# Layer 1's inverse width transform in 16 groups, two column quarters tripled by TensorE and two spread by six DMAs, in a two-layer Fourier convolution

## What was changed

S is made in 16 groups in place of 8. A group of the first eight puts quarter 0 three times on partitions 0 to 95 and quarter 3 once on partitions 96 to 127; one of the second eight does the same with quarter 1 and quarter 2. ScalarE writes the high part through a per-row mask that is 1 on the rows that need a low part (32 to 63) and on rows 96 to 127 and 0 elsewhere; VectorE subtracts it in place into S16, so that rows 0 to 31 and 64 to 95 become the rounded (high) values and rows 32 to 63 the low ones. Quarters 0 and 1 then need no DMA. Quarters 3 and 2, each held once, are spread by three DMAs each, six in all. Groups 8 to 11 are made before the first height product, groups 12 to 15 after the eighth; SyncE issues the DMAs of quarter 3 first, those of quarter 2 between the reload and the second store. The first third-row split moves from ScalarE to GpSimd, and VectorE turns its eighth tile after the first eight splits of S in place of ahead of them.

```diff
--- before.py
+++ after.py
@@ -119,7 +119,7 @@
 
     mask = np.zeros((P, MASKS))
     mask[33:66, 1] = 1
-    mask[31:62, 2] = 1
+    mask[32:64, 2] = mask[96:, 2] = 1
     mask[np.arange(P), 4 + np.arange(P) // 32] = 1
     mask[0:C, 8] = mask[C:, 9] = 1
     for layer in range(2):
@@ -1174,9 +1174,11 @@
                     return c.enter_context(nc.semaphore(f"{name}_2"))
 
                 BR, OU, LAG = 8, 3, 4
+
+                COMPACT, SPREAD_AT = (3, 2), (0, 10)
                 QUARTER = W // 4 * C
                 S16 = sb("S16", [P, W, C], F16)
-                high16, low16 = (sb(name, [P, W // 4, C], F16) for name in ("S_high", "S_low"))
+                Sh = sb("S_high", [P, 2, W // 4, C], F16)
                 Q16, Qf = rows_room[0:3 * R2, 0:C * KR].rearrange("p (c k) -> p c k", c=C), rows32(KR)
                 Wq = Wskip[:, :].rearrange("p (k c) -> p k c", c=C)
                 done = [*parts_of(xts_flat, 2, UNIT), rows_flat[:, 0:UNIT]]
@@ -1185,11 +1187,18 @@
                 stored = [sem(f"out_stored{s}") for s in range(OU)]
                 high, low, third = sem("rows_high"), sem("rows_low"), sem("third_rows")
                 s_ready, sh_ready, s_done = sem("s_ready"), sem("s_high_ready"), sem("s_done")
-                s_in = [sem(f"s_quarter_in{a}") for a in range(4)]
+                s_in = {a: sem(f"s_quarter_in{a}") for a in COMPACT}
                 z_ready, out_act, out_dve = sem("sum_ready"), sem("out_by_act"), sem("out_by_dve")
                 UC = NCH // UNITS
                 SB = CH // (W // 4)
-
+                PASSES = C // SB
+
+                def s_needed(g):
+
+                    return PASSES * (1 + g // (NCH // 4))
+
+                def s_bank(n):
+                    return (n if n < PASSES else UC + n % UC if n < PASSES + UC else n % UC)
 
                 def by_dve(g):
                     return g // UC >= UNITS // 2 and g % UC == 1 or g == NCH - 1
@@ -1211,21 +1220,29 @@
                     return to, Rp[g % BR][:, :].rearrange("p (n h) -> p n h", h=32)
 
 
-                def s_of(rows, n):
-
-                    return rows[:, :, SB * n:SB * n + SB]
+                def s_of(n):
+
+                    q, o = n // PASSES, SB * (n % PASSES)
+                    return S16[:, W // 4 * q:W // 4 * q + W // 4, o:o + SB], Sh[:, q, :, o:o + SB]
 
                 def s_sums(n):
 
-                    return Rp[n][:, :].rearrange("p (o w) -> p w o", o=SB)
+                    return Rp[s_bank(n)][:, :].rearrange("p (o w) -> p w o", o=SB)
                 block = c.enter_context(nc.Block())
 
                 @block.sync
                 def _(sp):
-                    def spread(a, copy, rows):
-
-                        sp.dma_start(S16[R2 * copy:R2 * copy + R2].rearrange("p w c -> p (w c)")[:, QUARTER * a:QUARTER * a + QUARTER],
-                                     rows[R2 * a:R2 * a + R2].rearrange("p w c -> p (w c)")).then_inc(s_in[a], 16)
+                    def spread(q):
+
+                        to = [S16[R2 * copy:R2 * copy + R2].rearrange("p w c -> p (w c)")[:, QUARTER * COMPACT[q]:QUARTER * COMPACT[q] + QUARTER]
+                              for copy in range(3)]
+                        high = Sh[3 * R2:, q].rearrange("p w c -> p (w c)")
+                        sp.wait_ge(sh_ready, PASSES * (q + 1))
+                        sp.dma_start(to[0], high).then_inc(s_in[COMPACT[q]], 16)
+                        sp.dma_start(to[2], high).then_inc(s_in[COMPACT[q]], 16)
+                        sp.wait_ge(s_done, PASSES * (q + 1))
+                        sp.dma_start(to[1], S16[3 * R2:].rearrange("p w c -> p (w c)")[:, QUARTER * q:QUARTER * q + QUARTER])\
+                            .then_inc(s_in[COMPACT[q]], 16)
 
                     def load(st):
 
@@ -1240,15 +1257,9 @@
                             wait_out(sp, g)
                         sp.dma_start(to, done[u % OU]).then_inc(stored[u % OU], 16)
 
-                    sp.wait_ge(sh_ready, C // SB)
-                    for a in (0, 1, 3, 2):
-                        spread(a, 0, high16)
-                        spread(a, 2, high16)
-                        if a == 0:
-                            sp.wait_ge(s_done, C // SB)
-                        spread(a, 1, low16)
                     todo = [(SCH * (SLOT1.index(SLOT1[st]) + 1), load, st) for st in range(SLOTS, MSTEPS)]
                     todo += [(UC * (u + 1) + 3, store, u) for u in range(UNITS)]
+                    todo += [(SPREAD_AT[q], spread, q) for q in range(2)]
                     for _, transfer, i in sorted(todo, key=lambda item: item[0]):
                         transfer(i)
                     for s in range(OU):
@@ -1260,8 +1271,9 @@
 
                         for u in range(SB):
                             for a in range(4):
-                                last = nc.tensor.matmul(Rp[n][R2 * a:R2 * a + R2, W // 4 * u:W // 4 * u + W // 4],
-                                                        Q16[:, SB * n + u, :], D16[:, W // 4 * a:W // 4 * a + W // 4],
+                                from_ = W // 4 * (n // PASSES if a < 3 else COMPACT[n // PASSES])
+                                last = nc.tensor.matmul(Rp[s_bank(n)][R2 * a:R2 * a + R2, W // 4 * u:W // 4 * u + W // 4],
+                                                        Q16[:, SB * (n % PASSES) + u, :], D16[:, from_:from_ + W // 4],
                                                         start=u == 0, stop=u == SB - 1)
                         return last
 
@@ -1290,65 +1302,91 @@
                                                     start=first and wp == 0, stop=not first and wp == 7)
                         return last
 
-                    for n in range(C // SB):
+                    for n in range(PASSES):
                         pe.wait_ge(low, SB * n // 16 + 1)
                         pe.wait_ge(third, SB * n // 16 + 1)
                         s_products(n).then_inc(s_ready, 1)
-                    for u in range(2):
-                        pe.wait_ge(s_done, UC * (u + 1))
-                        pe.wait_ge(turned_tiles, UC * (u + 1))
-                        skip_product(u, True)
+                    pe.wait_ge(s_done, UC)
+                    pe.wait_ge(turned_tiles, UC)
+                    skip_product(0, True)
+                    for n in range(PASSES, PASSES + UC):
+                        pe.wait_ge(s_done, n - UC + 1)
+                        s_products(n).then_inc(s_ready, 1)
                     for g in range(NCH):
                         st, u = g // SCH, g // UC
-                        if g % SCH == 0:
+                        if g % (NCH // 4) == 0:
+                            quarter = COLUMNS1[st] // 2
+                            if quarter in COMPACT:
+                                pe.wait_ge(s_in[quarter], 16 * 3)
+                            else:
+                                pe.wait_ge(s_done, s_needed(g))
+                        elif g % SCH == 0 and COLUMNS1[st] // 2 in COMPACT:
                             pe.wait_ge(s_in[COLUMNS1[st] // 2], 16 * 3)
+                        if g == UC:
+                            pe.wait_ge(s_done, PASSES + UC)
+                            pe.wait_ge(turned_tiles, 2 * UC)
+                            skip_product(1, True)
                         if u < 2:
                             sum_products(g, False).then_inc(z_ready, 1)
                         else:
-                            wait_out(pe, g - BR)
+                            if u == 2:
+                                pe.wait_ge(s_done, PASSES + g - UC + 1)
+                            else:
+                                wait_out(pe, g - BR)
                             sum_products(g, True)
                             if g % UC == UC - 1:
                                 pe.wait_ge(turned_tiles, g + 1)
                                 skip_product(u, False)
+                        if g == 2 * UC - 1:
+                            for n in range(PASSES + UC, 2 * PASSES):
+                                wait_out(pe, n - PASSES - UC)
+                                s_products(n).then_inc(s_ready, 1)
 
                 @block.scalar
                 def _(act):
                     def split(rows, g):
                         return nc.scalar.activation(sixteen(Q16[rows], g), sixteen(Qf, g), ACT.Copy, scale=tau[0:R2, 0:1])
-                    for n in range(-2, C // SB):
-                        g = n + 2
-                        if g < QG:
-                            split(slice(0, R2), g).then_inc(high, 1)
-                        if g == 0:
-                            split(slice(2 * R2, 3 * R2), g).then_inc(third, 1)
-                        if n >= 0:
-                            act.wait_ge(s_ready, n + 1)
-                            nc.scalar.activation(s_of(high16, n), s_sums(n), ACT.Copy).then_inc(sh_ready, 1)
+                    def s_high(n):
+                        act.wait_ge(s_ready, n + 1)
```

(36 more changed lines are left out.)

## The computation

```python
def _L1_conv_ref(x, conv, skip_kernel, skip_bias):        # x already group-normed
    w = conv[0] + 1j * conv[1]
    x_ft = jnp.fft.rfftn(x, axes=(-3, -2))
    out_trunc = jnp.einsum('bxyi,xyio->bxyo', x_ft[..., :16, :16, :], w)
    out_ft = zeros.at[:, :, :16, :16, :].set(out_trunc)
    spectral = jnp.fft.irfftn(out_ft, s=(256, 256), axes=(-3, -2))
    return spectral + x @ skip_kernel + skip_bias
...
x = x + _L0_conv_ref(_gn(x), ...)
x = x + _L1_conv_ref(_gn(x), L1_conv_conv, L1_conv_skip_kernel, L1_conv_skip_bias)
```

## The kernel as it stood

| | before |
|---|---|
| median of 3 runs | 352.2 us (351.96 to 352.43) |
| the profiled execution's own time | 352.73 us |
| its span, slowest core (core 7) | 350.9 us |
| spans of the 8 cores | 342.2 to 350.9 us |
| busy over the span: PE / DVE / ACT / POOL | 77% / 63% / 46% / 26% |
| mean DMA rate over the span | 258 GB/s |
| last chain, share of the span: DMA / PE / ACT | 10% / 5% / 3% |
| granted TensorE clock, core 7 | 0.886 |

### Its profile

How to read it: one execution, slowest core, us unless ns; L and a number is a source line. 1 busy time by engine, 2 the same in 40 slices (tenths; PEclk the granted TensorE clock), 3 DMA queues, 4 the chain that set the end, 5 groups by cost and what they waited for, 6 DMA issues and landing times. The chain is left out here.

```text
span 350.9 us, 7634 instructions; the slowest of 8 cores (342.2 to 350.9 us)
## 1 busy us (share of the span) xinstructions
PE 269.8 (77%) x3004; PEld 169.4 (48%) x3004; DVE 221.4 (63%) x753; ACT 161.3 (46%) x283; POOL 90.1 (26%) x94
## 2 busy tenths in 40 slices
PE   0467865864977599999989999968785792669990
PEld 0112511541443499987858877825443361235550
DVE  0078849967311590467889499897778999003951
ACT  1022512441312495877855644553557181157661
POOL 0000000004000016867859779850202000000000
PEclk9999989995898858999999999985997698559997
DMA  7997999999999983699886877382340599988997
GB/s 188 315 327 264 274 344 316 345 344 333 331 346 330 347 316 108 189 262 287 245 298 179 296 254 219 136 253 109 92 163 3 120 209 238 333 348 325 341 342 271
DMA packets 14807, 90.71 MB, mean 258 GB/s; under 512 B 2004, under 2 KB 2612, under 8 KB 6964
## 3 DMA queue, kind: packets, MB, share of 16 engines
q1 hardware_dynamic: 14772, 90.23, 79.5%
HBM read 68.20 MB, written 18.87 MB: 248 GB/s over the span
## 5 line engine op out<-in xcount | busy, mean ns | idle before, releaser
L1137 POOL TENSOR_TENSOR tiles<-tiles,act_out 128x512 f32<-128x512 f32 x64 | 80.4, 1272 | 26.3 <-ACT act_out L1098 25.7
L1025 PE MATMUL Rp<-Wskip,xts 128*128 128x128 f32 x512 | 71.5, 284 | 4.7 <-PEq L600 3.0
L1025 PEld LDWEIGHTS Rp<-Wskip,xts 128*128 128x128 f32 x512 | 68.6, 198 | 9.0 <-issue 3.6
L227 DVE BATCH_NORM_STATS2 bst<-tiles 128x6 f32<-128x64 f32 (+1 forms) x352 | 57.3, 241 | 8.8 <-POOL tiles L1137 8.7
L227 DVE BATCH_NORM_STATS2 rows<-tiles 128x6 f32<-128x256 f32 x128 | 42.2, 411 | 26.2 <-DMA tiles<-in_x 26.2
L180 PE MATMUL Yp<-tiles,tab 128*64 128x512 f32 x128 | 33.5, 671 | 25.8 <-DMA Rt<-in_tab_r 13.3
L1098 ACT ACTIVATE act_out<-Rp,itau 128x512 f32<-128x512 f32 x64 | 43.7, 684 | 19.9 <-PE Rp L1037 18.4
L592 DVE STREAM_TRANSPOSE tiles<-tiles 128x512 f32<-128x512 f32 x64 | 39.4, 675 | 0.8 <-PEq L600 0.8
L1330 ACT ACTIVATE xts<-Rp,itau 128x512 f32<-128x512 f32 x38 | 23.1, 690 | 32.2 <-DMA out<-xts 20.9
L1276 PE MATMUL Rp<-tiles,Wskip 32*64 32x512 f32 x512 | 36.6, 690 | 0.0
L180 PEld LDWEIGHTS Yp<-tiles,tab 128*64 128x64 f32 x128 | 9.4, 152 | 48.3 <-DMA tiles<-in_x 18.0
(11 more groups left out here) (167 smaller groups left out, 303.5 us busy)
## 6 DMA issues: line engine op xcount, KB each, us to landing
tiles<-in_x SPq DMA_DIRECT2D x11, 2048.0 KB, 18.9
xts<-in_xt SPq DMA_DIRECT2D x32, 512.0 KB, 5.6
out<-xts SPq DMA_DIRECT2D x11, 1024.0 KB, 7.3
tiles<-in_fw SPq DMA_DIRECT2D x4, 2048.0 KB, 19.2
more_weights_ahead<-in_fw SPq DMA_DIRECT2D x3, 2048.0 KB, 35.4
S<-in_conv SPq DMA_DIRECT2D x6, 1024.0 KB, 8.0
out<-rows SPq DMA_DIRECT2D x5, 1024.0 KB, 6.8
xts<-in_fw SPq DMA_DIRECT2D x1, 2048.0 KB, 16.8
```

The lines of the kernel that those rows point to most:

```text
L227: return nc.vector.bn_stats(bst[:, st, g, :], tiles.rearrange("p t b (w c) -> p (t b w) c", c=C)[:, :, 2 * g:2 * g + 2])
L1025: last = nc.tensor.matmul(Rp[ch % BR][:, P * i:P * i + P], xts[:, u % XT, P * wp:P * wp + P], Wskip[:, :], start=i == 0, stop=False)
L1137: nc.gpsimd.tensor_tensor(chunk(ch), chunk(ch), act_out[:, ch % AO, :], ALU.add).then_inc(x1_ready, 1)
```

## Measured

Run time went down by 1.2%.

The changed kernel takes 346.45 us, the median of four executions (346.14 to 350.72), against 352.08 us (351.32 to 352.43) for the kernel before, timed with it: 5.6 us less. The ratio is 0.9877, 95% interval 0.9832 to 0.9922, so at least 0.8% faster; by the ratio the gain is 4.3 us, less than by the medians, and one of the four executions lay at 350.72 us. All ratios leave out the few executions in which the cores of one die ran longer at a lower granted clock. The profiled execution took 346.26 us, its slowest core (core 4) spans 344.5 us.

A forecast was written before the change was run, and what follows sets the result against it. The DMA engines were taken to bound layer 1's last part: 8.0 us saved at most, less 2 us idleness, less some TensorE-paced stretches, gives 5.4 us net. Predicted 346.8 us, range 343.0 to 351.3.

The forecast's parts named there:

- The copies at 8.0 us: Layer 1's last part: removing six of twelve 256 KB copies, 1.57 MB at 196 GB/s, saves 8.0 us of DMA time.
- the bytes alone: Layer 1's last part: the saving was reckoned from the removed copies' 1.57 MB at 196 GB/s, 8.0 us.
- about 7 us earlier: First store, issued at 288.28 us behind twelve copies' issues, goes out near 281 us; same gain, not a second one.
- The 2 us of idle DMA engines: Second store held on SyncE until the last added group is split and three copies issued: 2 us of DMA idleness.
- The 0.6 us for TensorE's pace: Store stretches where TensorE, not DMA, sets the pace return some of the saving, up to 0.6 us.
- The added groups on ScalarE: Eight more groups of S add 8 x 580 ns on ScalarE, 4.6 us.
- The way to the other side: At about 285 us the last four groups run serially, DMA drains, TensorE stays low-clocked: about 355 us; slower 0.08.

## Looking back

### Why the prediction was right

**The main cause.** The kernel became faster because it makes six copies of 256 KB within SBUF where it made twelve, and the DMA engines are busy for less time: 57.5 us in place of 65.9 us in the last part of layer 1 (mean of the 8 cores), 8.4 us less, while their idle time grew by 2.6 us. 8.4 less 2.6 is the 5.8 us by which the part became shorter. The experiments bear out both sides. Leaving six other copies of that size out of the kernel before (those of quarters 3 and 2 in place of 0 and 1; half of the height products then read other columns of S) gave a ratio of 0.9793 (0.9738 to 0.9847), 7.2 us less, with 7.6 us less busy time; putting six such copies into the changed kernel, ahead of its second store, took 1.9% back, 6.7 us, with 6.2 us more busy time. The eight added groups of S cost 2 to 3 us of that gain: without them the changed kernel stood at a ratio of 0.9816 in place of 0.9877, and its DMA engines were idle for 2.2 us less. 7.2 less 2 to 3 is 4 to 5 us, beside a measured gain of 4.3 us by the ratio and 5.6 us by the medians.

**The copies at 8.0 us.** The forecast took 1.57 MB at the 196 GB/s of the stretches in which the copies move, not at the 363 GB/s of the stores, which would have been 4.3 us. The size was right: 7.2 us by the times, 8.4 us less busy time by the trace. The mean DMA rate shows why the copies are dear for their bytes: 197 GB/s at a share of 0.98 before, 347 GB/s at 1.01 where the changed kernel has mostly stores and the reload. The Trainium skill, in "SBUF — State Buffer", section "Door 1: The DMA port swizzle", states that 32 neighbouring partitions reach only 8 of SBUF's 16 DMA ports, at 27.2 GB/s each, which is an estimate of 218 GB/s for such a transfer; every copy here reads 32 partitions and writes 32. The trace agrees in size: 197 GB/s over the 8 us, and single stretches of 4 us between 276 and 284 us, with copies from different 32 partitions in flight, between 176 and 225 GB/s on all cores. Whether the ports are what limits them here, no run shows.

**What the forecast put on the bytes alone.** Six spare copies of only 16 KB in the same place cost 2.7 us of the 6.7 us that six of 256 KB cost; the size made up about 4.1 us (2.1 to 6.0). SyncE needed 6.61 us to issue the small ones, and the second store went out 6.4 us later. Yet the DMA engines were idle no longer than in the changed kernel (19.8 and 20.1 us) and busy for 2.0 us more. So a part of the price of a copy doesn't go with its bytes. Whether it is time of the engines for each DMA or the issue on SyncE is open, and that the six copies which the change removes split in the same shares was not measured.

**The first store "about 7 us earlier".** It was 5.8 us earlier after the first row split (16.3 and 22.1 us). The forecast had the first four of the added groups stand ahead of the second unit only; in the kernel they stand ahead of the first height product, and so ahead of the first store: without the added groups it was issued at 14.1 us, 8.0 us earlier than before. The forecast called the earlier store the same gain seen from the other side, not one of its own, and that held: with the first store moved up by 5.0 us in the kernel before and all twelve copies kept, the time was 350.75 us beside 349.68 us, no gain.

**The 2 us of idle DMA engines.** The size was near (2.6 us by the trace, 2.2 us of it gone without the added groups) and the place wrong, so a part of it is luck. The forecast had the idle time fall where the second store is held for the last four groups. It did not: from 284 to 300 us the share is 1.01 on the slowest core. The engines stood idle ahead of that: from 12.0 to 16.3 us after the first split the mean share is 0.19 in place of 1.02, since three copies are not enough to fill the time until the first store. Three spare copies of 256 KB put into that idle stretch showed no cost (ratio 0.9882 beside 0.9877, a difference of -0.7% to 0.8%), and took up 4.3 us of idle time.

**The 0.6 us for TensorE's pace.** This term, which brought the sum from 6.0 to 5.4 us, was not tested by itself.

**The added groups on ScalarE.** The forecast added 8 x 580 ns. The high part is now scaled by a mask, and one takes 698 ns in place of 580 ns, so ScalarE has 16 x 698 - 8 x 580 ns = 6.5 us more and not 4.6 us. VectorE's split stayed as it was (682 and 681 ns). Beside the DMA engines neither showed in the sum by more than the 2 to 3 us above.

**The way to the other side.** It asked for DMA engines that drain while the last four groups run, and TensorE at a low clock behind it. TensorE's granted clock was indeed 0.50, its level of 1.2 GHz, from 288 to 292 us, and the second store was issued only 24.4 us after the first split, but the first store and the reload of 2 MB kept the engines full over that time. A low clock doesn't go with a lower DMA rate in these two executions: it stood at 0.61 from 300 to 320 us before and is 1.00 after, while the DMA share of that stretch is 0.86 and 0.88, and the engines moved 329 and 324 GB/s.

What stays open: the changed kernel was timed in another set of executions than the experiments (kernel before at 352.08 us, in the others at 349.68 and 351.22 us), so the shares of size, fixed cost and groups rest on differences of ratios, each uncertain by 0.6% to 0.8%, and the busy and idle times on one profiled execution of each kernel. That late copies cost and that the order of the first store alone doesn't gain is beyond that; that three early copies cost less than half of six late ones is so too (0.3% to 1.6% less), but not that they cost nothing.

### What to carry to other kernels

Where stores set the end, look at what else passes through the DMA engines from the first result on, and at what rate: copies within SBUF of 32 partitions each moved at 197 GB/s and mostly stores at 347 GB/s, both with full DMA engines, so a copied byte took about 1.8 times as long, and letting compute engines with idle time write the copies in place paid, even with twice the groups. Then ask where in time the bytes lie, since three copies in idle DMA time ahead of the first store showed no cost, and six behind it cost 6.7 us. Moving the first store ahead of the same work in the queue gained nothing here.

### What the runs showed of the hardware

- The issue of a DMA on SyncE takes a time that its size does not explain: six copies of 16 KB on 32 partitions took 6.61 us, 1.1 us each, over a stretch with a DMA share of 1.00, and six of 256 KB took 8.64 us; the median store of 1 MB took 0.33 us, and the one right behind the small copies 0.45 us. The Trainium skill, in "DMA: Bandwidth & Descriptors", section "Issuing engines are not separate DMA queues", says that the time on the sequencer to initiate a DMA is usually small beside the DMA itself; here the issues of the six copies of 16 KB took longer than the 0.5 us that is the estimate for their 96 KB at 196 GB/s. With them the kernel was 0.8% slower and its DMA engines busy for 2.0 us more; how much of that is the issue, no run shows.
- A copy out of PSUM on ScalarE with a scale for each row took 698 ns and one without took 580 ns, 118 ns apart, for the same 128 x 512 float32 to float16. The Trainium skill, in "ScalarE: Activation LUTs", section "What ACT_TABLE_LOAD costs", states that each per-partition operand adds about 93 ns; the trace agrees in kind and shows 25 ns more.
